# Two-layer conditioned transformer on 8 cores: later weight loads issued by ScalarE instead of SyncE

## The edit

In the table of steps nine load steps are renamed from `load` to `aload`; SyncE skips those, and ScalarE issues them when it comes to that step in its own program, with the same waits. `load` and `ld` take the issuing engine as an argument and are otherwise the same (its body is left out below, as it is printed above). `load mlp 1` stays with SyncE, as do the stacks, the rows of maxima and the stores.

```diff
-load qk 0, load v 0, load rows 0, load mod_b 0, load ones 0, load context 0, load kv 0, turn1 1, k 0, load pqc 0,
-load mod_a 1, k_parts 0, q 0, q_parts 0, prep 1, k 1, load mod_b 1, load rows 1, fold_b 0, add_p 0, add_p 1, k_parts 1,
+load qk 0, load v 0, load rows 0, load mod_b 0, load ones 0, load context 0, load kv 0, turn1 1, k 0, aload pqc 0,
+aload mod_a 1, k_parts 0, q 0, q_parts 0, prep 1, k 1, aload mod_b 1, aload rows 1, fold_b 0, add_p 0, add_p 1, k_parts 1,
...
-rows 1 2, rows 1 3, scores 0 0, rows 2 0, rows 2 1, scores 0 1, rows 2 2, scores 0 2, load kv 1, load mlp 0, max_row 1,
-rows 2 3, scores 0 3, load qk 1, values 0 0, load v 1, rows 3 0, values 0 1, values 0 2, prep 3, fold2 0 0, fold2 0 1,
+rows 1 2, rows 1 3, scores 0 0, rows 2 0, rows 2 1, scores 0 1, rows 2 2, scores 0 2, aload kv 1, aload mlp 0, max_row 1,
+rows 2 3, scores 0 3, aload qk 1, values 0 0, aload v 1, rows 3 0, values 0 1, values 0 2, prep 3, fold2 0 0, fold2 0 1,
...
-values 1 0, rows 4 0, scores 1 3, values 1 1, turn_u 0, load pqc 1, scores 2 0, values 1 2, values 1 3, take_u 1,
+values 1 0, rows 4 0, scores 1 3, values 1 1, turn_u 0, aload pqc 1, scores 2 0, values 1 2, values 1 3, take_u 1,
...
+        def ld(e, dst, src, done):
+            e.dma_start(dst, src).then_inc(done, 16)
+
+        def load(e, what, i):
...
+            elif what == "mod_a":
+                if i:
+                    e.wait_ge(prep_full, PREP.index(("mod_a", 0)) + 1)
+                ld(e, ada_a, a[f"ada_a{i}"], ld_ada[2 * i])
...
             for step, *i in ORDER:
                 if step == "load":
-                    load(*i)
+                    load(e, *i)
...
         @block.scalar
...
             for step, *i in ORDER:
-                if step == "turn1":
+                if step == "aload":
+                    load(e, *i)
+                elif step == "turn1":
                     p = i[0]
```

More of the change, by code:

```diff
@@ L411, in build @@
         block = ctx.enter_context(nc.Block())
+        def ld(e, dst, src, done):
+            e.dma_start(dst, src).then_inc(done, 16)
+        def load(e, what, i):
+            if what == "x":
+                ld(e, tiles1(i), a["x"].rearrange("(t p) d -> p t d", p=P)[:, TH * i:TH * (i + 1), :], (ld_x0, ld_x1)[i])
+            elif what == "cols":
+                ld(e, cols, a["cols"], ld_cols)
+            elif what == "const":
+                ld(e, const, a["const"], ld_const)
+            elif what == "context":
+                ld(e, cxt[:, 0], a["ctxt"], ld_ctx)
+                ld(e, cx, a["ctx"], ld_ctx)
+                ld(e, mask8, a["mask"], ld_ctx)
+            elif what == "mod_a":
+                if i:
+                    e.wait_ge(prep_full, PREP.index(("mod_a", 0)) + 1)
+                ld(e, ada_a, a[f"ada_a{i}"], ld_ada[2 * i])
+            elif what == "mod_b":
+                if i:
+                    e.wait_ge(prep_full, PREP.index(("mod_b", 0)) + 1)
+                ld(e, ada_b, a[f"ada_b{i}"], ld_ada[2 * i + 1])
+            elif what == "rows":
+                ld(e, rowv[:, i], a[f"rowv{i}"][0:NROW].partition_broadcast(P), ld_rows[i])
+                ld(e, gate[:, i], a[f"rowv{i}"][NROW:].partition_broadcast(P), ld_rows[i])
+            elif what == "qk":
+                ld(e, w_qk[:, i], a[f"qk{i}"], ld_qk[i])
+            elif what == "v":
+                ld(e, w_v[:, i], a[f"v{i}"], ld_v[i])
+            elif what == "kv":
+                ld(e, w_kv[:, i], a[f"kv{i}"], ld_kv[i])
+            elif what == "pqc":
+                ld(e, w_pqc[:, i], a[f"pqc{i}"], ld_pqc[i])
+            elif what == "mlp":
+                if i:
+                    e.wait_ge(mo_full, ALL0)
+                ld(e, w_1, a[f"w1{i}"], ld_12[i])
+                ld(e, w_2, a[f"w2{i}"], ld_12[i])
+            elif what == "ones":
+                e.wait_ge(ones_ready, 1)
+                ld(e, kst[ROWS:, :, :], onesb[0:PARTS, :].unsqueeze(1).broadcast_to([PARTS, H, N]), fill_k)
@@ L413, in _ @@
         @block.sync
         def _(e):
[L415 to L457, removed]
@@ L464, in stack_side @@
                     to = dst[HD * t:HD * (t + 1), :, cs].rearrange("d (i c) n -> d i c n", c=KC)[:, :, ch, :]
-                    ld(to, part[:, k, ch, cs], stack[i if side == "k" else min(i, 2)])
+                    ld(e, to, part[:, k, ch, cs], stack[i if side == "k" else min(i, 2)])
             for step, *i in ORDER:
                 if step == "load":
-                    load(*i)
+                    load(e, *i)
                 elif step == "k_parts":
@@ L485, in _ @@
                     heads = slice(head(g, 0, 0), head(g, G - 1, SETS - 1) + 1, KC)
-                    ld(qst[ROWS:, heads, queries(c)], mrow[0:m, g % 2, 0:n], mr_in[g % 2])
+                    ld(e, qst[ROWS:, heads, queries(c)], mrow[0:m, g % 2, 0:n], mr_in[g % 2])
                 elif step == "fc2" and i[0] >= 2:
@@ L489, in _ @@
                     e.wait_ge(x3, BEFORE[i[0]] + 1)
-                    ld(out[t * P:(t + 1) * P, :], x[:, t, :], st_out)
+                    ld(e, out[t * P:(t + 1) * P, :], x[:, t, :], st_out)
             e.wait_ge(st_out, 16 * TH)
```

## The program it belongs to

```python
shift_sa, scale_sa, gate_sa, shift_ff, scale_ff, gate_ff = split(silu(t_emb) @ ada_w + ada_b, 6)
q, k, v = split((ln(x) * (1 + scale_sa) + shift_sa) @ qkv_w + qkv_b)     # 16 heads of 16
x = x + gate_sa * (softmax(q @ k.T * SCALE) @ v @ sa_proj_w + sa_proj_b)
x = x + cross_attention(ln(x), context)                                   # q_w, kv_w, ca_proj_w
x = x + gate_ff * (gelu((ln(x) * (1 + scale_ff) + shift_ff) @ fc1_w + fc1_b) @ fc2_w + fc2_b)
# x: (4, 512, 256) f32; both layers in a row
```

## Where the time went without the edit

| what | value |
|---|---|
| runs | 285.87, 289.4, 290.8 us |
| span of the profiled execution | 288.5 us |
| TensorE busy | 240.1 us (83%) |
| VectorE busy | 159.2 us (55%) |
| ScalarE busy | 107.3 us (37%) |
| DMA queue of SyncE | 20.04 MB, 31.9% of 16 engines' span |

### One profiled run, no edit

How to read it: one execution, slowest core, us unless ns; L and a number is a source line. 1 busy time by engine, 2 the same in 40 slices (tenths; PEclk the granted TensorE clock), 3 DMA queues, 4 the chain that set the end, 5 groups by cost and what they waited for, 6 DMA issues and landing times.

```text
span 288.5 us, 4562 instructions; the slowest of 8 cores (280.3 to 288.5 us)
## 1 busy us (share of the span) xinstructions
PE 240.1 (83%) x1694; PEld 148.9 (52%) x1694; DVE 159.2 (55%) x325; ACT 107.3 (37%) x220; POOL 67.5 (23%) x142
## 2 busy tenths in 40 slices
PE   0689956499989999998889979818979989685996
PEld 0635611234444663546537768705757666443884
DVE  2422798354588878465175543107845885488310
ACT  2010102143567565664544034000633747243331
POOL 2205931034211121003200122202305761402100
PEclk9997985557799999999999999987979999999799
DMA  6999999921300000000000003970890000000000
GB/s 114 247 287 245 204 255 200 315 95 43 113 2 3 1 3 1 2 0 3 1 0 0 0 2 48 104 66 1 252 155 1 4 3 5 0 0 3 0 18 18
DMA packets 12987, 20.33 MB, mean 70 GB/s; under 512 B 1493, under 2 KB 10405, under 8 KB 12197
## 3 DMA queue, kind: packets, MB, share of 16 engines
q1 hardware_dynamic: 12965, 20.04, 31.9%
HBM read 14.12 MB, written 0.26 MB: 50 GB/s over the span
## 4 chain that ended last, share of the span: by engine, by line
PE 44%; DVE 11%; DMA 5%; issue 3%; ACT 3%; POOL 3%; SPq 1%; POOLq 0%; DVEq 0%; ACTq 0%
PE PB L962 12%; PE A L962 10%; PE R L962 9%; PE OA L962 8%; DMA qst<-qpart 3%; PE MI L1142 2%; DVE cmax L822 2%; DMA qst<-mrow 2%; DVE wide L823 2%; DVE stat L637 1%; DVE tok L648 1%; DVE cqt L839 1%; DVE x L763 1%; POOL rstd L507 1%; DVE nmax L721 1%
## 5 line engine op out<-in xcount | busy, mean ns | idle before, releaser
L721 DVE TENSOR_REDUCE nmax<-R 128x1 f32<-128x512 f32 (+1 forms) x96 | 62.1, 685 | 26.9 <-PE R L962 26.0
L909 ACT ACTIVATE ring<-A 128x512 f32<-128x512 f32 x96 | 52.1, 596 | 39.0 <-PE A L962 36.3
L962 PE MATMUL R<-kst,qst 96*128 96x512 bf16 (+1 forms) x128 | 39.1, 390 | 12.3 <-DMA qst<-qpart 8.5
L962 PE MATMUL A<-qst,kst 99*128 99x256 bf16 (+1 forms) x256 | 33.5, 265 | 6.7 <-DMA qst<-mrow 6.5
L962 PE MATMUL OA<-ring,vaug 128*32 128x256 f32 (+1 forms) x512 | 32.0, 353 | 0.3 <-ACT u L916 0.3
L962 PEld LDWEIGHTS A<-qst,kst 99*128 99x128 bf16 x256 | 21.1, 104 | 18.3 <-DMA qst<-mrow 7.4
L962 PEld LDWEIGHTS R<-kst,qst 96*128 96x128 bf16 x128 | 11.0, 104 | 31.1 <-DVE nmax L721 15.3
L506 POOL TENSOR_SCALAR rstd<-mv 128x2 f32<-128x2 f32 (+1 forms) x12 | 2.3, 191 | 83.7 <-DVE mv L640 83.6
L557 POOL TENSOR_SCALAR mpart<-nmax 128x8 bf16<-128x8 f32 x16 | 3.2, 200 | 78.4 <-DVE nmax L721 57.0
L901 ACT CAST mrow<-MI 12x256 bf16<-12x256 f32 (+1 forms) x16 | 4.8, 299 | 41.4 <-PE MI L962 41.3
L962 PEld LDWEIGHTS OA<-ring,vaug 128*32 128x32 f32 x512 | 12.7, 113 | 10.9 <-issue 6.8
(11 more groups left out here) (176 smaller groups left out, 393.2 us busy)
## 6 DMA issues: line engine op xcount, KB each, us to landing
w<-in_w SPq DMA_DIRECT2D x4, 1024.0 KB, 10.7
kst<-kpart SPq DMA_DIRECT2D x24, 128.0 KB, 5.9
qst<-qpart SPq DMA_DIRECT2D x18, 128.0 KB, 9.3
ada_b<-in_ada_b SPq DMA_DIRECT2D x2, 1024.0 KB, 14.1
w_pqc<-in_pqc SPq DMA_DIRECT2D x2, 768.0 KB, 11.6
rowv<-in_rowv SPq DMA_DIRECT2D x2, 640.0 KB, 12.5
ada_a<-in_ada_a SPq DMA_DIRECT2D x2, 512.0 KB, 12.4
w_qk<-in_qk SPq DMA_DIRECT2D x2, 512.0 KB, 6.9
```

Source lines behind the costliest of these rows:

```text
L721: e.tensor_reduce(to, r, AX.X, ALU.max, negate=True).then_inc(s_max, 1)
L909: e.activation(ring[:, m % RING, :], A[:, m % 2, :], ACT.Exp).then_inc(exp_done, 1)
L962: return e.matmul(o, l, r, start=start, stop=stop, skip_group_check=True)
```

## A guess before measuring

The prediction took layer 0's start as bound by transfers and TensorE as nearly full afterwards: first stack 6 us late, scores 2.2 us late, so 289.4 + 2.2, about 291.5 us, 8 times in 10 between 284.8 and 296.5.

## On the chip

Slower: a run takes 3.0% more time than it did.

The changed kernel took 297.11 us (median of 4 runs, 294.8 to 298.74) against 289.88 us before on the same chip (median of 4, 285.87 to 290.8). The medians are 7.2 us (2.5%) apart. The ratio is 1.0297 with a 95% interval of 1.0235 to 1.0359: about 3% slower. The profiled execution is the one of 294.8 us; its slowest core, again core 0, spans 292.8 us.

What follows compares the result with a forecast made beforehand.

Steps and rivals of the forecast that it cites:

- Sharing between the queues: Layer 0's start: ScalarE's loads share the DMA engines evenly with the stacks; first stack lands near 44.5 us, 6 us late.
- The ada_b of layer 0: Layer 0's start: with even shares, the remaining 2.1 us of its transfer become about 4.
- what the rows give back: First rows to first scores: rows need 11.2 us, second stack and maxima land meanwhile; scores near 56 us, +2.2 us.
- the later loads: After the first scores: no term for these; TensorE, nearly full, was to hand the 2.2 us delay on.
- The issues on ScalarE: On ScalarE: about 0.5 us per issue, mostly in its idle time; nothing added.
- The way to the other side: Layer 0's start: stacks get most of the engines, first stack lands by 38 us, 4.25 us wait goes; 285 us.

## Afterwards

### Why the prediction was wrong: the right mechanism, two terms mis-sized

**The main cause.** The change was forecast to be 2.2 us slower, and it is about 3% slower (medians 297.11 against 289.88 us, 7.2 us apart). The cause is that 2.0 MB of layer 1's weights (ada_b, the row vectors, the gates) overtook the first stack of q and k parts. Before, they stood behind it in one queue. Issued by ScalarE from 26.6 us on into another queue, they ran beside it, and the first rows started at 44.1 us instead of 37.8 (mean of 8 cores). With the first four of the moved steps alone on ScalarE the kernel was 2.2% slower; with the same four, but these 2.0 MB held back until the stack had landed, 0.6%, and the first rows were back at 37.7 us. With the whole change and the same holding back it was 1.0% slower (interval from 0.5% faster to 2.6% slower), with first rows at 37.9 us.

**Sharing between the queues: right in kind, the exact hit partly luck.** The forecast took even shares for the two queues and a first stack landing near 44.5 us on the profiled core; the trace has 44.49, and 42.7 to 45.1 us over the eight cores. But the steps on the way came out otherwise. ScalarE issued its loads at 18.8 and 26.6 us, not at 20.4 and 30.4. The ada_b of layer 0, which was to land 2 us later for the sharing, landed no later: the product that needs it started at 21.2 us instead of 22.5. And the shares were not quite even: from 29.3 us, when the earlier weights have landed (ada_a, issued at 19.2 us, takes 10.1 us), to 42.9 us, when the last of the 2.0 MB has, the engines moved 232 to 238 GB/s, about 3.2 MB, so the weights had up to some 60%. The Trainium skill, in "DMA: Bandwidth & Descriptors", section "Rules for kernel authors", says that spreading transfers over SyncE, ScalarE and GpSimd brings no bandwidth, because all run on the same 16 DMA engines and interleave; it saves issue time only. The trace agrees: no slice of the first 58 us moves more than 267 GB/s now, against 315 before.

**The term that was mis-sized: what the rows give back.** This is the step that failed first. The forecast said that of the 6 us delay all but 2.2 us would be absorbed, because the scores had been waiting 4.25 us for the first row of maxima. On that core it happened nearly so: scores at 56.01 us instead of 53.77. But that core had the longest such wait of the eight (the others 0 to 3.0 us). Over the eight cores, the stretch from first rows to first scores was 13.8 us before and 11.5 us after, so 2.3 us were absorbed, and of 6.3 us of delay 4.0 were handed on. With the first four steps alone on ScalarE it was again 2.3 us: there the first rows came 7.7 us late, 5.4 us reached the first scores, no wait for a later row of maxima followed, and the kernel was 2.2% slower.

**The term that was left out: the later loads.** The forecast added nothing for the other loads and let the delay be handed on as it was. ScalarE walks its program in order, so kv 1 and mlp 0 (layer 1's w_kv and the MLP weights, 2.6 MB) are issued behind the exponentials of the third scores, at 62.1 to 63.4 us instead of 46.8 to 48.2 us. Before, they moved at about 50 to 58 us, ahead of the second row of maxima (315 GB/s in the slice from 51 to 58 us). That stretch now goes unused (3 GB/s at 51 to 59 us), and the load runs into the second row of maxima, which is issued at 63.8 us and for which TensorE then waits 0 to 2.9 us (mean 1.4). In the traces the delay is 4.0 us at the first scores and 5.2 us at the fifth copy of `u`; on the core that the forecast was read from it goes from 2.2 to 5.7 us. What this costs in time is not shown: alone on ScalarE, the last five steps cost 0.3% (from 0.2% faster to 0.7% slower), and the first four alone had lagged 5.1 us at the same copy. So what the five add lies at the edge of what the runs can tell.

**What stays open.** Of the 7.2 us between the medians the forecast had 2.2. The two terms together bring the lag in the traces to 5.2 us; the rest of the 7.2 us is in no trace.

**The issues on ScalarE: nearly right to leave out.** In the changed kernel a transfer takes 0.33 to 0.56 us to issue, partly under a running activation; the activation behind the three issues at 26.6 us starts 3.1 us earlier than before, not later. In one place they do stand in the way: on every core ScalarE's copy of the second row of maxima starts 0.7 us late behind the issue of the MLP weights, so that row's transfer is issued 0.7 us later; how much of the 1.4 us wait this makes, no run shows.

**The way to the other side** (the stacks get most of the engines, 285 us) did not come about: the first rows came 6.3 us late.

### What to carry to other kernels

A single queue is also an order of service. Here the 2.0 MB that stood behind the first stack in its queue did not make it late (first rows at 37.8 us on average, and at 36.7 us with only the last five loads moved; with the 2.0 MB moved far later and the other early loads on ScalarE, at 39.1 us), while beside it, in a second queue, they did (44.1 us). Before moving loads to another issuer, ask for each of them what it stood behind, and whether anything needs it soon; a load that nothing needs for 100 us should wait for the landing of the urgent one, not merely be issued elsewhere. And size the delay that a later wait can absorb from all cores, not from the slowest one alone: here that core was the one with the largest wait to absorb.

### What the runs showed of the hardware that was not expected

- ScalarE's transfers are issued while its activation runs: w_pqc's issue and the activation before it both start at 18.77 us. Only one idle stretch of ScalarE in the first 130 us, 0.7 us before the copy of the second row of maxima, is put down to issuing, on each of the eight cores.
- The DMA engines can be full and move different amounts: with the first four steps on ScalarE and the 2.0 MB moved far later, 158 GB/s between 30 and 38 us on one core and 189 GB/s on another, and first rows 7 us apart. The cause stayed open.
- TensorE's granted clock stood at its lower level (0.50, 1.2 GHz) after the long wait, and stayed there while the rows went in short bursts paced by VectorE. Core 0 of the changed kernel, with the clock in the third column from the end:

```profile
46.00:54.00 8.00, 6.35 (x13) 1.08 (x12) 6.72 (x11) 1.65 (x2) 0.82 (x4) 0.50 0.53 91
54.00:62.00 8.00, 7.46 (x23) 2.62 (x23) 6.51 (x11) 2.51 (x5) 0.80 (x4) 0.50 0.00 1
```

A scores group of four products took 1.06 us there, against 0.60 us at the higher level in the kernel before (at 67.9 us). But the kernel before stood at the lower level too when its first scores ran (1.03 us at 53.77 us):

```profile
46.00:54.00 8.00, 3.20 (x8) 0.59 (x7) 3.87 (x6) 1.28 (x1) 0.80 (x4) 0.50 1.03 249
```

On this core the clock is back at full from about 82 us in the changed kernel and from about 76 us before, 6 us apart, about as much as the lag itself. So the lower level is not something that only the change brought in.
